# 26 of 170 edge columns placed by TensorE products instead of scatter DMAs, in a graph layer on one core

## The edit

The records shrink from four words to two: the first is `(source in its tile) * 256 + (target in its window)`, the second the edge's weight. POOL scatters columns 0 to 143 only. For each of the other 26 columns DVE builds a one-hot of the edge's row in the table (128 wide) and, for both words, a one-hot of its chunk multiplied by the word (216 wide each); PE multiplies them and sums the 26 products in one PSUM bank. DVE adds that bank to the loaded `got` and takes the key apart into two floats before the chunks. Every bucket gets one chunk at least, so the table has 216 chunks and `adj` needs no memset. The ten additions of the bias to `rec` move into the chunk loop, one every 16 chunks, and the run-up is 6 products instead of 12.

```diff
-NCH = (NE + NB * (CH - 1)) // CH
+NCH = (NE + NB * (CH - 1)) // CH + 1
-RW = 4
+RW = 2
+KEY = 256
+PCOLS = 26
+P0 = EC - PCOLS
+RS = 4
-RUN_UP = 12
+RUN_UP = 6
 # SyncE
-            sp.wait_ge(slot_st, 16 * EC)
+            sp.wait_ge(slot_st, 16 * P0)
             sp.dma_start(got[:, :, :], slots.rearrange("(p c) k -> p c k", p=128)).then_inc(ld_got, 16)
+            sp.wait_ge(sort_hot, PCOLS)
             sp.dma_start(w1_sb[0][:, :, :], w1f[:, 0:KD // 2, :]).then_inc(ld_w1, 16)
 # POOL
-            for g in range(NG):
+            pool.wait_ge(key_ok, 1)
+            for g in range((P0 + GC - 1) // GC):
...
-                for c in range(g * GC, (g + 1) * GC):
+                for c in range(g * GC, min((g + 1) * GC, P0)):
 # PE
-            pe.wait_ge(slot_st, 16 * EC)
+            for j in range(PCOLS):
+                pe.wait_ge(sort_hot, j + 1)
+                pe.matmul(bank[1][:, 0:RW * NCH].rearrange("p (k c) -> p k c", k=RW), row_1h[:, j % RS, :],
+                          chunk_1h[:, j % RS, :, :], start=(j == 0), stop=(j == PCOLS - 1)).then_inc(sort_ps, 1)
+            pe.wait_ge(slot_st, 16 * P0)
             for _ in range(RUN_UP):
 # DVE, before the slots are worked out
-            dve.scalar_tensor_tensor(record[:, :, 0], s_hi[:, :], -float(TP), src_i[:, :], ALU.mult, ALU.add)
-            dve.scalar_tensor_tensor(record[:, :, 1], d_hi[:, :], -float(WIN), dst_i[:, :], ALU.mult, ALU.add)
-            dve.memset(record[:, :, 3], 0.0)
+            dve.scalar_tensor_tensor(s_lo[:, :], s_hi[:, :], -float(TP), src_i[:, :], ALU.mult, ALU.add)
+            own_step(dve.scalar_tensor_tensor(record[:, :, 0], d_hi[:, :], -float(WIN), dst_i[:, :], ALU.mult, ALU.add))
+            dve.scalar_tensor_tensor(record[:, :, 0], s_lo[:, :], float(KEY), record[:, :, 0], ALU.mult,
+                                     ALU.add).then_inc(key_ok, 1)
 # DVE, after the attention
-            dve.memset(adj[:, :], 0.0).then_inc(adj_zero, 1)
             mix_add(NT - 2)
             mix_add(NT - 1)
+            dve.wait_ge(num_used, NT)
+            dve.tensor_copy(at_chunk[:, :], s_hi[:, P0:EC])
+            own_step(dve.scalar_tensor_tensor(at_row[:, :], s_hi[:, P0:EC], -float(CH), slot_i[:, P0:EC], ALU.mult,
+                                              ALU.add))
+            for j in range(PCOLS):
+                if j >= RS:
+                    dve.wait_ge(sort_ps, j - RS + 1)
+                dve.tensor_scalar(row_1h[:, j % RS, :], const("cols")[0:TP, 0:CH], at_row[:, j:j + 1], None, ALU.is_equal)
+                for i in range(RW):
+                    last = dve.tensor_scalar(chunk_1h[:, j % RS, i, :], const("cols")[0:TP, 0:NCH], at_chunk[:, j:j + 1],
+                                             record[:, P0 + j, i:i + 1], ALU.is_equal, ALU.mult)
+                last.then_inc(sort_hot, 1)
             dve.memset(d_hot[:, :, WIN:AW], 1.0)
-            for t in range(NT):
-                dve.wait_ge(mix_ok, t + 1)
-                dve.tensor_tensor(rec[:, t, :], rec[:, t, :], bias("p"), ALU.add).then_inc(bp_ok, 1)
             dve.wait_ge(ld_got, 16)
+            dve.wait_ge(sort_ps, PCOLS)
+            own_step(dve.tensor_tensor(table[:, :, :], got[:, :, :].rearrange("p c k -> p k c"),
+                                       bank[1][:, 0:RW * NCH].rearrange("p (k c) -> p k c", k=RW), ALU.add))
+            own_step(dve.tensor_copy(key_i[:, 0, :], table[:, 0, :]))
+            own_step(dve.tensor_scalar(key_i[:, 1, :], key_i[:, 0, :], KEY.bit_length() - 1, None, ALU.logical_shift_right))
+            dve.tensor_copy(ends_f[:, 0, :], key_i[:, 1, :])
+            own_step(dve.scalar_tensor_tensor(ends_f[:, 1, :], key_i[:, 1, :], -float(KEY), table[:, 0, :], ALU.mult, ALU.add))
             for c in range(NCH):
...
-                dve.tensor_scalar(d_hot[:, c % RB, 0:WIN], const("cols"), got[:, c, 1:2], None, ALU.is_equal)
-                dve.tensor_scalar(s_hot[:, c % RB, 0:TP], const("cols")[:, 0:TP], got[:, c, 0:1], got[:, c, 2:3],
+                dve.tensor_scalar(d_hot[:, c % RB, 0:WIN], const("cols"), ends_f[:, 1, c:c + 1], None, ALU.is_equal)
+                dve.tensor_scalar(s_hot[:, c % RB, 0:TP], const("cols")[:, 0:TP], ends_f[:, 0, c:c + 1], table[:, 1, c:c + 1],
                                   ALU.is_equal, ALU.mult).then_inc(chunk_ok, 1)
+                if c % 16 == 15 and c // 16 < NT:
+                    t = c // 16
+                    dve.wait_ge(mix_ok, t + 1)
+                    dve.tensor_tensor(rec[:, t, :], rec[:, t, :], bias("p"), ALU.add).then_inc(bp_ok, 1)
 # ACT
-            act.wait_ge(adj_zero, 1)
```

More of the change, by code:

```diff
@@ L162, in build @@
         of_b = place("of_b", E0 + 6344, [TP, 4, 2, NB])
-        zeros = place("zeros", E0 + 6344, [128, 172])
+        zeros = place("zeros", E0 + 6344, [128, 72])
         adj = place("adj", 0, [TP, (NB + SPARE) * AW])
@@ L168, in build @@
         adjT = place("adjT", 13560, [TP, NT, N])
+        chunk_1h = place("chunk_1h", 13568, [TP, RS, RW, NCH])
+        row_1h = place("row_1h", 15296, [TP, RS, 128])
         got = place("got", 32216, [128, NCH, RW])
-        s_hot = place("s_hot", 33272, [128, RB, 126])
-        d_hot = place("d_hot", 34032, [128, RB, 252])
+        table = place("table", 32648, [128, RW, NCH])
+        key_i = place("key_i", 33080, [128, 2, NCH], I32)
+        ends_f = place("ends_f", 33512, [128, 2, NCH])
+        s_hot = place("s_hot", 33944, [128, RB, 126])
+        d_hot = place("d_hot", 34704, [128, RB, 252])
         hidc = place("hidc", 26064, [128, 2, WIN])
@@ L215, in build @@
         prs = sb("prs", [TP, 3, NB])
-        some = sb("some", [TP, NB])
+        s_lo = sb("s_lo", [TP, EC])
+        at_row = sb("at_row", [TP, PCOLS])
+        at_chunk = sb("at_chunk", [TP, PCOLS])
         of_c = sb("of_c", [TP, 5, 2])
@@ L311, in build @@
             sem("num_ps"), sem("num_used"), sem("ao_ok"), sem("aoT_ps"), sem("aoT_ok"), sem("mix_ps"), sem("mix_ok"))
-        adj_zero, chunk_ok, chunk_ps, win_ok = sem("adj_zero"), sem("chunk_ok"), sem("chunk_ps"), sem("win_ok")
+        key_ok, sort_hot, sort_ps, chunk_ok, chunk_ps, win_ok = (
+            sem("key_ok"), sem("sort_hot"), sem("sort_ps"), sem("chunk_ok"), sem("chunk_ps"),
+            sem("win_ok"))
         rinv_ok, even_ok, odd_ok, turn_ps, turn_a, turn_v = (
@@ L361, in _ @@
             sp.wait_ge(zeros_set, 1)
-            slots_v = slots.rearrange("(p a n) k -> p a (n k)", p=128, a=5)
-            sp.dma_start(slots_v, zeros[:, :].unsqueeze(1).to_broadcast([128, 5, 172])).then_inc(slot_zero, 16)
+            slots_v = slots.rearrange("(p a n) k -> p a (n k)", p=128, a=6)
+            sp.dma_start(slots_v, zeros[:, :].unsqueeze(1).to_broadcast([128, 6, 72])).then_inc(slot_zero, 16)
             xv = x.rearrange("(t p) d -> p t d", p=TP)
@@ L869, in _ @@
                                        ALU.logical_shift_right))
-            own_step(dve.tensor_copy(prs[:, 0, :], pr_i[:, 1, :]))
+            own_step(dve.tensor_scalar(prs[:, 0, :], pr_i[:, 1, :], 1.0, None, ALU.max))
             own_step(dve.tensor_tensor_scan(prs[:, 1, :], prs[:, 0, :], prs[:, 2, :], 0.0, ALU.add, ALU.add))
@@ L901, in _ @@
             chunks = const("chunks")[0:TP, :].unsqueeze(2).to_broadcast([TP, 2, NB])
-            dve.tensor_scalar(some[:, :], prs[:, 0, :], 0.0, None, ALU.is_gt)
-            dve.tensor_tensor(of_b[:, 0, :, :], ends, chunks, ALU.is_le)
+            dve.tensor_tensor(of_b[:, 1, :, :], ends, chunks, ALU.is_le)
             dve.tensor_tensor(of_b[:, 2, :, :], ends, chunks, ALU.is_equal)
             own_step(dve.scalar_tensor_tensor(of_b[:, 3, :, :], ends, -1.0, chunks, ALU.add, ALU.is_equal))
-            own_step(dve.tensor_tensor(of_b[:, 1, :, :], of_b[:, 0, :, :],
-                                       some[:, :].unsqueeze(1).to_broadcast([TP, 2, NB]), ALU.mult))
-            own_step(dve.tensor_reduce(of_c[:, 0:4, :], of_b[:, :, :, :], X, ALU.add))
+            own_step(dve.tensor_reduce(of_c[:, 1:4, :], of_b[:, 1:4, :, :], X, ALU.add))
             dve.tensor_copy(bank_i[:, 0, :], of_c[:, 1, :])
-            dve.tensor_scalar(of_c[:, 4, :], of_c[:, 0, :], float(NB - 1), float(AW), ALU.min, ALU.mult)
+            dve.tensor_scalar(of_c[:, 4, :], of_c[:, 1, :], float(NB - 1), float(AW), ALU.min, ALU.mult)
             own_step(dve.tensor_scalar(of_c[:, 2:4, :], of_c[:, 2:4, :], 1.0, None, ALU.min))
@@ L1255, in _ @@
             act.wait_ge(top_sb, 1)
-            act.activation(record[:, :, 2], wraw[:, :], ACT.Exp, bias=top[:, 3:4]).then_inc(w_exp, 1)
+            act.activation(record[:, :, 1], wraw[:, :], ACT.Exp, bias=top[:, 3:4]).then_inc(w_exp, 1)
             for k in range(KD):
```

## What the kernel has to compute

```
def _L0_gnn_ref(source_features, weighting_gate, rel_pair_idx, Wm, bm, W1, b1, gamma, beta, W2, b2):
    src, dst = rel_pair_idx[:, 0], rel_pair_idx[:, 1]          # 21250 edges, 1250 nodes
    m = jnp.maximum(jnp.max(weighting_gate), 0.0)
    exp_e = jnp.exp(weighting_gate - m)
    row_sum = jax.ops.segment_sum(exp_e, src, num_segments=n_nodes)
    atten_e = exp_e / (row_sum[src] + 1e-06)
    Mfeat = source_features @ Wm + bm
    out0 = jax.ops.segment_sum(atten_e[:, None] * Mfeat[dst], src, num_segments=n_nodes)
    out1 = jax.ops.segment_sum(atten_e[:, None] * Mfeat[src], dst, num_segments=n_nodes)
    h = jnp.concatenate([out0, out1], axis=-1) @ W1 + b1
    h = jax.nn.relu(_layernorm(h, gamma, beta))
    h = jax.nn.relu(h @ W2 + b2)
    return jnp.where((row_sum > 0)[:, None], h, 0.0)
```

## Baseline

| what | value |
|---|---|
| median of 3 runs | 692.33 us |
| profiled execution: its own time | 691.0 us |
| profiled execution: its span | 689.1 us |
| PE / DVE / ACT / POOL busy | 548.6 / 414.3 / 240.3 / 268.6 us |
| mean granted TensorE clock | 0.895 of full speed |
| chain that ended last: PE / POOL / issue / DVE | 49% / 31% / 10% / 6% |
| POOL's scatters (line 407) | 170, first at 28.7 us, last at 301.1 us |
| their share of the chain | 31% |
| from the issue of a scatter to its landing | 2.6 us median |

### One profiled run, no edit

How to read it: one execution, slowest core, us unless ns; L and a number is a source line. 1 busy time by engine, 2 the same in 40 slices (tenths; PEclk the granted TensorE clock), 3 DMA queues, 4 the chain that set the end, 5 groups by cost and what they waited for, 6 DMA issues and landing times.

```text
span 689.1 us, 9287 instructions
## 1 busy us (share of the span) xinstructions
PE 548.6 (80%) x2607; PEld 401.3 (58%) x2607; DVE 414.3 (60%) x983; ACT 240.3 (35%) x741; POOL 268.6 (39%) x220
## 2 busy tenths in 40 slices
PE   4819999999989900039999999998999878179993
PEld 0518888888878700025555555554898656058882
DVE  6686667776677690016777777775432464925553
ACT  0503334433521100003444444444422234435651
POOL 0288768886887887740000000000000232435521
PEclk9959999999999955559999999999999985569998
DMA  8910000000000000030000000000000096133310
GB/s 202 364 22 3 3 3 4 2 3 3 3 2 3 3 2 2 2 131 19 0 1 2 1 1 1 1 1 0 1 1 1 0 392 245 16 109 103 107 54 26
DMA packets 16308, 31.75 MB, mean 46 GB/s; under 512 B 8598, under 2 KB 9741, under 8 KB 15237
## 3 DMA queue, kind: packets, MB, share of 16 engines
q1 hardware_dynamic: 8101, 23.57, 9.9%
q0 software_dynamic: 8160, 7.60, 6.5%
HBM read 25.04 MB, written 7.82 MB: 48 GB/s over the span
## 4 chain that ended last, share of the span: by engine, by line
PE 49%; POOL 31%; issue 10%; DVE 6%; DMA 1%; ACT 1%; SPq 0%; DVEq 0%; POOLq 0%; ACTq 0%
POOL slots L407 31%; PE banks L652 19%; PE banks L784 5%; PE banks L649 5%; PE banks L518 4%; PE banks L671 3%; PE banks L688 3%; PE banks L729 2%; PE banks L664 2%; DVE hot L850 1%; PE banks L713 1%; PE banks L636 1%; PE banks L775 1%; DVE xn L1135 1%; PE banks L721 1%
## 5 line engine op out<-in xcount | busy, mean ns | idle before, releaser
L407 POOL DMA_INDIRECT slots<-record,row_i x170 | 214.1, 1259 | 87.3 <-issue 87.3
L652 PE MATMUL banks<-d_hot,s_hot 128*125 128x251 f32 x430 | 148.0, 426 | 0.0
L1335 ACT ACTIVATE adj<-banks x215 | 79.1, 381 | 166.8 <-PE banks L652 165.0
L1069 DVE TENSOR_SCALAR d_hot<-cst,got 128x250 f32<-128x250 f32 x215 | 75.5, 351 | 89.3 <-DMA got<-slots 49.7
L414 POOL TENSOR_TENSOR rec<-rec,upd 125x512 f32<-125x512 f32 x10 | 13.1, 1322 | 260.0 <-ACT upd L1381 260.0
L1070 DVE TENSOR_SCALAR s_hot<-cst,got 128x125 f32<-128x125 f32 x215 | 73.4, 341 | 0.0
L649 PEld LDWEIGHTS banks<-hlf 1*125 1x125 f16 x215 | 27.5, 128 | 74.9 <-issue 74.9
L652 PEld LDWEIGHTS banks<-d_hot,s_hot 128*125 128x125 f32 x430 | 63.0, 185 | 3.2
L518 PE MATMUL banks<-w_hi,xT_hi 128*125 128x512 f32 (+1 forms) x160 | 60.2, 376 | 0.0
L636 PE MATMUL banks<-cst 128*128 128x250 f32 x24 | 8.1, 514 | 63.7 <-DMA slots<-record,row_i 63.7
L518 PE MATMUL banks<-w_hi,xT_lo 128*125 128x512 f32 (+1 forms) x160 | 58.6, 366 | 0.0
(11 more groups left out here) (248 smaller groups left out, 1017.2 us busy)
## 6 DMA issues: line engine op xcount, KB each, us to landing
w_raw<-in_w2f SPq DMA_DIRECT2D x4, 1024.0 KB, 8.3
w_raw<-in_wqkv SPq DMA_DIRECT2D x4, 768.0 KB, 18.4
slots<-record,row_i POOLq DMA_INDIRECT x170, 2.6
rec<-in_x SPq DMA_DIRECT2D x2, 1120.0 KB
x_rows<-rec SPq DMA_DIRECT2D x10, 224.0 KB
w1a<-in_w1f SPq DMA_DIRECT2D x1, 2048.0 KB, 7.7
w1b<-in_w1f SPq DMA_DIRECT2D x1, 2048.0 KB, 16.5
b_sb<-in_b2f SPq DMA_DIRECT2D x1, 2048.0 KB, 22.6
```

The source lines that it names most:

```text
L407: pool.indirect_dma_start(slots, bass.IndirectOffsetOnAxis(ap=row_i[:, c:c + 1], axis=0), record[:, c, :], None).then_inc(slot_st, 16)
L652: pe.matmul(banks[0:TP, bass.ds(b_in, 1), 0:AW], s_hot[:, c % RB, 0:TP], d_hot[:, c % RB, 0:AW], start=False, stop=True, skip_group_check= ...
L1069: dve.tensor_scalar(d_hot[:, c % RB, 0:WIN], const("cols"), got[:, c, 1:2], None, ALU.is_equal)
L1335: act.activation(adj[:, bass.ds(w, AW)].unsqueeze(1), banks[0:TP, bass.ds(b_out, 1), 0:AW], ACT.Copy).then_inc(win_ok, 1)
```

## Forecast, written ahead of the run

Ahead of the chunk loop only POOL's chain of scatters was taken to bound the kernel. 692.3 - 43.1 (earlier first chunk) + 0.8 (one more chunk) + 1.5 (slowed POOL) = 651.5 us, range 646.5 to 659.

## Timing with the edit

The kernel now needs 5.9% less time.

The changed kernel took 651.16 us (median of 4 runs, 646.13 to 655.13) where the kernel before took 691.74 us beside it (4 runs, 689.74 to 692.93). The ratio is 0.9412, with a 95% interval of 0.9323 to 0.9502. The profiled execution took 646.1 us, with a span of 644.3 us, so it is one of the short ones.

The account below looks back on a forecast made before the run.

Parts of the forecast that it names:

- the request at 263.0: Before the chunk loop: the 144th scatter, at 260.33 us, becomes the last; with 2.67 us behind it `got` is requested.
- POOL slowed by a busy DVE: POOL's scatters ahead of the chunk loop: a busy DVE slows them, giving back about 1.5 us.
- The sort hides: Beside the scatters: the sort starts near 241 us, ends by 265, before the table is there at 266.0.
- PE's cost as the doubt: PE in the sort: 1.18 us per 432-column product, 31 us in all, clearly less at full clock; called less sure.
- a sort at the lower clock throughout: PE in the sort: should its clock stay low throughout, the cost is only about 7 us.
- Five short steps at 2.2 us: DVE between the table's arrival and the first chunk: taking the key apart adds some 2.2 us by estimate.
- two one-hots at 0.6: After the key is taken apart: two one-hots, 0.6 us, then PE's first chunk near 268.9 us.
- The strongest rival: Chunk loop: additions or new scalar operands slow chunks from 0.78 to 1.0 us, 47 us more, 699 us; slower: chance 0.02.
- 0.8 was allowed: Chunk loop: one chunk more, at 50 us for 64, gives back 0.78 us, entered in the sum as 0.8.
- the sum: Whole kernel: 692.3 - 43.1 (first term, earlier first chunk) + 0.8 (extra chunk) + 1.5 (slowed POOL) = 651.5 us.

Follow-up runs that it names:

- the second set of runs: The changed kernel run once more with no edit: 648.23 us (4 runs, 643.95 to 651.08; ratio 0.9371, 0.9297 to 0.9445).

## Looking back

### Why the prediction was right

**The main cause.** From 240 us to the request for the table PE waited for nothing but POOL's scatters, one every 1.49 us, and the change takes 26 of them off that chain. They and one pause of 2 us of POOL's among them filled 40.8 us of the old timeline; the request came 41.7 us earlier and the first chunk 43.2 us earlier. With every other part of the change kept and all columns scattered, the kernel took 692.77 us against 692.62 before (ratio 1.0007, 0.9978 to 1.0037). With 26 scatters left out of the kernel before, and nothing put in their place, it took 654.34 us against 689.92. With 13 columns sorted it took 668.73 us, and the first chunk moved by 19.8 and 19.6 us from 0 to 13 to 26. Narrow records, the missing memset, the moved additions and the short run-up together bring nothing measurable in the time without the sort. In the profile of the kernel with all columns scattered they brought the last chunk forward by 2.5 us, and the part after it was 4.2 us longer.

**The request for the table.** The prediction read the 144th scatter's start off the old trace (260.33 us) and put the request at 263.0. It came at 262.12, because scatters did not slow down but got quicker. The 1.5 us given back for "POOL slowed by a busy DVE" is a step that failed. What slows a scatter in the old trace is an addition of two tensors in SBUF: three scatters beside the ten bias additions took 1.45 to 1.50 us instead of 1.19, and those additions are now in the chunk loop. From the kernel before:

```profile
251.68 5.50 DVE L1062 TENSOR_TENSOR rec<-rec,bia 125x512 f32<-125x512 f32 x9
251.98 1.45 POOL L407 DMA_INDIRECT slots<-record,row_i  x1 [0.30 <-issue]
253.74 1.50 POOL L407 DMA_INDIRECT slots<-record,row_i  x1 [0.31 <-issue]
255.54 1.50 POOL L407 DMA_INDIRECT slots<-record,row_i  x1 [0.30 <-issue]
```

Beside the one-hots the scatters kept 1.19 us, and DVE gave way: a pair of one-hots took 1.01 us instead of 0.69. With the scatters beside the sort left out, the 26 columns took 20.9 us instead of 24.9.

The page "SBUF — State Buffer" of the Trainium skill, section "SBUF: two separate sides", says that VectorE (DVE) and GpSimd (POOL) share a pair of ports under an exclusive lock, held for a whole instruction, and warns of VectorE keeping GpSimd from writing its DMA descriptors. The scatters beside two-tensor additions, 0.3 us longer, agree with it in direction. Beside the one-hots the loser was VectorE, and it lost about 0.3 us for each scatter and not the scatter's 1.19 us; here the measurement decides. No run here shows that the ports are the cause.

**The sort hides, almost.** It was said to start near 241 us and to end by 265 us, from 78 one-hots at 0.30 us, with PE's cost as the doubt, and so to hide behind the load of the table, expected at 266.0. It started at 239.74; DVE was done at 264.66 and PE about a microsecond later, and DVE's addition of the table began at 266.17. The table had landed near 264.6, so the sort was the last to end, by about 1.5 us: that it would hide is another step that missed. The first chunk came when it was forecast because two misses cancel: the table was there 1.4 us sooner (0.9 us by the request, 0.5 us by the load of half the bytes) and the sort ended that much later.

DVE was slowed by the scatters beside it, and PE's weight loads waited 16.5 us for one-hots within the sort. A product took PE 0.72 us at full clock, where 1.18 us was allowed, from a run-up that was partly at the lower clock. With the memset back in front, the sort began with a clock of 0.50, where a product took 1.44 us. This lasted for some 5 us, and the 26 columns took DVE 22.9 us all the same, less than the changed kernel's 24.9, as half as many scatters ran beside them. The forecast that a sort at the lower clock throughout costs only about 7 us is too low by these numbers: 26 products at 1.44 us from 240.8 us would end near 278, by estimate 12 us after the 265.7 us of the changed kernel. No run held the clock down so long.

What the missing memset is worth, two runs show. With all columns scattered its absence brought nothing measurable. With the sort in place and the memset back, the first chunk came 7.7 us later and the kernel took 660.79 us instead of 648.23. The rest lies in the part after the last chunk, which was 5.8 us longer in that profile and varies from run to run.

**From the request to the first chunk.** Five short steps at 2.2 us and two one-hots at 0.6 were forecast. The 2.2 us had no row of the old trace behind it; the steps measured 1.86 us (266.17 to 268.03), and it was 0.74 us more to PE's start. The first chunk came at 268.77 us for a forecast of 268.9.

**The loop.** The strongest rival was a chunk loop slowed by the additions or the new operands. From the first product to the last chunk's second one took 168.1 us before (215 chunks) and 168.5 us after (216), 0.4 us more where 0.8 was allowed. The ten additions fit into DVE's idle time.

**What the sum left out.** The part after the last chunk, which the change does not touch, took 209.0 us in the old profile and 207.0 to 213.2 us in the others. The long and the short ones part for the most between 57 and 108 us behind the last chunk. From 90 to 100 us behind it TensorE's granted clock is at 0.50, the lower of its levels (1.2 of 2.4 GHz), in the five long ones, and has a mean of 0.67 in the three short ones. PE is partly idle in this stage and waits mainly for DVE. The spread of 6 us is larger than every term of the sum but the first, and a part of why the median (651.16) sits within 0.4 us of the forecast is luck: the changed kernel took 648.23 us in the second set of runs. What decides between the courses in this stage was not tested, nor whether the clock is the cause or goes along with it. The Trainium skill's page "TensorE: Matmul & The Clock Gate", section "What's actually happening", says that the moment of the change of clock differs from run to run of one kernel; the traces agree in that one program had mean clocks of 0.92 to 0.943.

### What to carry to other kernels

Where one engine's serial chain is what all others wait for, count its instructions: each one moved to an idle engine is worth its full pitch, until the moved work ends last itself, as it did here by 1.5 us. Read off the old timeline the instruction that will be the last one, and not an average pitch: 26 times 1.49 us is 38.7 us, and the timeline has 40.8. Work put into the gap needs its start freed too: the memset was hidden for as long as the gap was empty, and cost 7.7 us at the first chunk once the sort stood behind it. When two things end within a microsecond or two of each other, a forecast can hit the time and miss which of them ends last.

### What the runs showed of the hardware

- An indirect scatter from POOL took 1.19 us plus 0.30 us of issue, alike for records of four words and of two.
- It delays a one-input f32 one-hot on DVE by about 0.3 us and isn't delayed by it; beside f32 additions of two SBUF tensors the scatter itself took up to 1.50 us.
- A product of 432 f32 columns took 0.72 us at a granted clock of 1.00 and 1.44 us at 0.50, against DVE's 0.8 to 1.0 us a column.
- After an idle stretch of 64 us the run-up of 12 products of 250 f32 columns held PE for 8.2 us and one of 6 for 5.21 us. Where the sort had kept PE at a clock of 1.00, 6 took 2.69 us.
